# One attention and expert block: start-up reordered, first layer norms shared with ScalarE, later layer norms spread over a group

### What does this kernel compute?

```python
# x: (4, 512, 512), c: (4, 512), wmod: (512, 3072), all float32
mod = (_silu(L0_c) @ L0_wmod).reshape(4, 6, 1, -1)
sa, ca, ga, sb, cb, gb = (mod[:, 0], mod[:, 1], mod[:, 2], mod[:, 3], mod[:, 4], mod[:, 5])
ga = (2 * (ga >= 0) - 1) * jnp.maximum(jnp.abs(ga), 0.25)     # gb the same
h = _layernorm(x, axis=-1) * (1 + ca) + sa
x = x + ga * attention(h)      # 32 query heads, 8 key/value heads of 128, rotary, causal window of 128
h = _layernorm(x, axis=-1) * (1 + cb) + sb
x = x + gb * experts(h)        # base product, 8 low-rank experts of rank 16, top 2
```

### Which lines change?

The first modulation is computed as rows of 512 columns, each of the four blocks of the contraction into a column strip of the array of its own (PSUM partitions 0, 32, 64, 96), and small products with a picking matrix add the four and turn them into columns. The remaining modulation puts its four parts into the four strips and is done ahead of the last of the first projections. The first x is loaded ahead of the modulation weights, and the tables ahead of the second x. The first projection waits for each row block by itself. Of the first row blocks ScalarE modulates two; it also normalises all rows but those of batch 0. One step of the inverse root has three operations in place of four. The statistics and the inverse root of batches 2 and 3 move from the start-up into the group before the one with the layer norms, and their normalising to ScalarE, over the end of that group and the start of the next.

```diff
--- before.py
+++ after.py
...
-        mod_rows = [over(f"mod_rows{i}", room, [B, 2, D]) for i, room in enumerate(["pT_hi", "pT_lo"])]
+        mod_rows, mod2_rows_kept = over("mod_rows", "pT_hi", [P, 2, D]), over("mod2_rows_kept", "pT_lo", [P, D])
+        pick = sb("pick", [P, B])
...
-            with eng.Fori(0, HKV - 1) as G:
+            with eng.Fori(0, HKV - 2) as G:
                 emit(G, 0)
+            emit(HKV - 2, 0, norm=True)
...
+                sp.dma_start(acc[:, 0:QB, :], x_rows[:, 0:QB, :]).then_inc(x_loaded[0], 16)
                 for j in range(2):
                     sp.dma_start(wm[j][:, :, :], wmod_k[:, :, j, :]).then_inc(wm_loaded[j], 16)
-                sp.dma_start(acc[:, 0:QB, :], x_rows[:, 0:QB, :]).then_inc(x_loaded[0], 16)
...
+                sp.dma_start(tab[:, 0:2 * S + 4 * P], tables[:, 0:2 * S + 4 * P]).then_inc(tab_loaded, 16)
                 sp.dma_start(acc[:, QB:2 * QB, :], x_rows[:, QB:2 * QB, :]).then_inc(x_loaded[1], 16)
-                sp.dma_start(tab[:, 0:2 * S + 4 * P], tables[:, 0:2 * S + 4 * P]).then_inc(tab_loaded, 16)
...
-                pe.wait_ge(cT_ready, 1)
-                for j in range(2):
+                def mod_partials(j):
                     pe.wait_ge(wm_loaded[j], 16)
+                    for k in range(KT):
+                        mm = pe.matmul(p_t[32 * k:32 * k + B, j, :], cT[:, k, :], wm[j][:, k, :], start=True, stop=True)
+                    mm.then_inc(mod_rows_ready, 1)
+                def mod_columns(j):
+                    pe.wait_ge(mod_kept, j + 1)
                     for n in range(KT):
-                        for k in range(KT):
-                            at = (j * KT + n) * B
-                            mm = pe.matmul(p_o[:, at:at + B], wm[j][:, k, n * P:(n + 1) * P], cT[:, k, :],
-                                           start=(k == 0), stop=(k == KT - 1))
-                mm.then_inc(mod_ready, 1)
+                        at = (j * KT + n) * B
+                        mm = pe.matmul(p_o[:, at:at + B], mod_rows[:, j, n * P:(n + 1) * P], pick[:, :], start=True, stop=True)
+                    mm.then_inc(mod_ready, 1)
...
+                    if first and i == 0 and term == 0:
+                        pe.wait_ge(h_hi, k + 1)
...
+                    if first and i == 0 and term == 1:
+                        pe.wait_ge(h_done, k + 1)
...
-                for n in range(KT):
-                    turn_rows(n, 0, n, ring[n % 2])
-                pe.wait_ge(h_done, KT)
-                for m in range(len(PROJ) * MM):
+                pe.wait_ge(cT_ready, 1)
+                pe.wait_ge(rows_cleared, 1)
+                mod_partials(0)
+                mod_partials(1)
+                pe.wait_ge(pick_ready, 1)
+                mod_columns(0)
+                mod_columns(1)
+                for k in range(KT):
+                    turn_rows(k, 0, k, ring[k % 2])
+                for m in range((len(PROJ) - 1) * MM):
+                    n = KT + m // MM
+                    project(m, 0, ring[n % 2], n, 0, first=True)
+                pe.wait_ge(wm2_loaded, 64)
+                for k in range(KT):
+                    for i, j in enumerate(MOD2):
+                        mm = pe.matmul(p_t[32 * i:32 * i + B, 1, :], cT[:, k, :], wm[j][:, k, :], start=(k == 0), stop=(k == KT - 1))
+                mm.then_inc(mod2_rows, 1)
+                for m in range((len(PROJ) - 1) * MM, len(PROJ) * MM):
                     n = KT + m // MM
                     project(m, 0, ring[n % 2], n, 0)
-                for k in range(KT):
+                for k in range(2):
                     n = rows_at(1) + k
                     turn_rows(n, 1, k, ring[n % 2])
+                pe.wait_ge(mod2_kept, 1)
+                for k in range(KT):
+                    mm = pe.transpose(p_o[:, k * P:(k + 1) * P], mod2_rows_kept[:, k * P:(k + 1) * P], ident)
+                mm.then_inc(mod2_ready, 1)
                 scores(0, 0, 0, 0)
-                pe.wait_ge(wm2_loaded, 64)
-                for i, (j, dst) in enumerate(zip(MOD2, (p_o, p_w, p_t[:, 0, :], p_t[:, 1, :]))):
-                    for k in range(KT):
-                        mm = pe.matmul(dst[0:B, :], cT[:, k, :], wm[j][:, k, :], start=(k == 0), stop=(k == KT - 1))
-                    mm.then_inc(mod2_rows, 1)
-                for i in range(len(MOD2)):
-                    pe.wait_ge(mod2_kept, i + 1)
-                    for k in range(KT):
-                        at = (i * KT + k) * B
-                        mm = pe.transpose(p_o[:, at:at + B], mod_rows[i // 2][:, i % 2, k * P:(k + 1) * P], ident[0:B, 0:B])
-                mm.then_inc(mod2_ready, 1)
+                for k in range(2, KT):
+                    n = rows_at(1) + k
+                    turn_rows(n, 1, k, ring[n % 2])
+                turn_probs(0, start=True)
                 pe.wait_ge(mod2_copied, 3)
-                turn_probs(0, start=True)
                 pe.wait_ge(h_done, PAIR * KT)
...
+                for j in range(2):
+                    act.wait_ge(mod_rows_ready, j + 1)
+                    nc.scalar.copy(mod_rows[:, j, :], p_t[:, j, :]).then_inc(mod_kept, 1)
+                def first_modulate(k):
+                    act.wait_ge(mod_copied, 2)
+                    act.wait_ge(proj_ready, k + 1)
+                    if k == 3:
+                        act.wait_ge(h_done, 2)
+                    nc.scalar.activation(hf[1][:, :], ring[1][:, :], ACT.Identity, bias=sT[0][:, k, 0:1],
+                                         scale=gT[0][:, k, 0:1]).then_inc(act_modulated, 1)
+                def first_hi(k):
+                    if k % 2 == 0:
+                        act.wait_ge(proj_freed, k // 2 + 1)
+                    else:
+                        act.wait_ge(act_modulated, k // 2 + 1)
+                    nc.scalar.copy(hT[0][0][:, k, :], hf[k % 2][:, :]).then_inc(h_hi, 1)
+                def normalise(t):
+                    act.wait_ge(norm_ready, 1 if t < 2 * QB else 2)
+                    nc.scalar.activation(acc[:, t, :], acc[:, t, :], ACT.Identity, bias=nmr[:, t:t + 1],
+                                         scale=rstd[:, t:t + 1]).then_inc(x_normed, 1)
                 act.wait_ge(wqkv_loaded, 48)
-                for piece in qkv_hi:
+                weight_hi(qkv_hi[0])
+                weight_hi(qkv_hi[1])
+                first_modulate(1)
+                first_hi(0)
+                first_hi(1)
+                weight_hi(qkv_hi[2])
+                first_modulate(3)
+                first_hi(2)
+                first_hi(3)
+                for piece in qkv_hi[3:]:
                     weight_hi(piece)
-                for k in range(KT):
-                    rows_hi(rows_at(0) + k, k, 0, k)
                 for i in range(6):
                     if i < 5:
                         n = KT + i
                         swap_halves(n, i, i % 2, ring[n % 2])
+                    if i in (2, 3):
+                        normalise(QB + 2 * i - 4)
+                        normalise(QB + 2 * i - 3)
                     if i > 0:
                         rope_to_hi(i - 1, (i - 1) % 2, q_or_k(0, 0, i - 1))
-                for k in range(KT):
+                    if i == 4:
+                        act.wait_ge(mod2_rows, 1)
+                        nc.scalar.copy(mod2_rows_kept[:, :], p_t[:, 1, :]).then_inc(mod2_kept, 1)
+                for k in range(2):
                     rows_hi(rows_at(1) + k, KT + k, 1, k)
                 exps(0)
-                for i, src in enumerate((p_o, p_w, p_t[:, 0, :], p_t[:, 1, :])):
-                    act.wait_ge(mod2_rows, i + 1)
-                    nc.scalar.copy(mod_rows[i // 2][:, i % 2, :], src[0:B, :]).then_inc(mod2_kept, 1)
+                for k in range(2, KT):
+                    rows_hi(rows_at(1) + k, KT + k, 1, k)
                 probs_hi(0)
...
+                            if norm and b == 1 and r > 1:
+                                normalise(PAIR * QB + 2 * r - 4)
+                                normalise(PAIR * QB + 2 * r - 3)
+                            if ln and b == 0 and r < 2:
+                                normalise(PAIR * QB + 2 * r + 4)
+                                normalise(PAIR * QB + 2 * r + 5)
...
+                nc.vector.memset(p_t[:, :, :], 0.0).then_inc(rows_cleared, 1)
+                dve.wait_ge(ident_loaded, 16)
+                nc.vector.tensor_reduce(pick[:, :], ident.rearrange("p (k q) -> p q k", k=KT)[:, 0:B, :], AX.X,
+                                        ALU.add).then_inc(pick_ready, 1)
...
+                def rsqrt_step(lo, hi):
+                    a, b2, y = nwt[:, 0, lo:hi], nwt[:, 1, lo:hi], rstd[:, lo:hi]
+                    link(nc.vector.tensor_tensor(b2, y, y, ALU.mult))
+                    link(nc.vector.tensor_tensor(b2, b2, a, ALU.mult))
+                    link(nc.vector.scalar_tensor_tensor(out=y, in0=b2, scalar=1.5, in1=y, op0=ALU.add, op1=ALU.mult))
...
```

(114 more changed lines are left out.)

14 lines of the change are left out of this document (6 added, 8 removed).

### What did one profiled run look like?

The page is one execution under the profiler, slowest core; times in us unless marked ns, Lnnn a source line. Parts: engine busy times, 40 slices in busy tenths (PEclk is TensorE's granted clock), DMA queues, the critical chain, the costliest instruction groups (busy, mean ns, idle before and its releaser), DMA issues.

```text
span 1543.2 us, 23432 instructions
## 1 busy us (share of the span) xinstructions
PE 1459.2 (95%) x7376; PEld 1200.9 (78%) x7376; DVE 1082.3 (70%) x1786; ACT 794.4 (51%) x2109; POOL 818.1 (53%) x701
## 2 busy tenths in 40 slices
PE   5899999999999999998999999999999999986687
PEld 5488888888888888877788888888888888875565
DVE  6777667766776776777667767677766767777784
ACT  1355555555555555555555555555555555544231
POOL 2555455545455546456555555465554555457354
PEclk9999999999999999999999999999999999998799
DMA  9101010100101010101002010101010101110011
GB/s 354 53 28 42 27 41 27 41 27 27 41 0 48 20 41 27 41 28 41 28 1 66 3 41 27 41 27 41 27 41 27 41 27 41 55 62 1 0 55 55
DMA packets 48811, 64.09 MB, mean 42 GB/s; under 512 B 5756, under 2 KB 22268, under 8 KB 48776
## 3 DMA queue, kind: packets, MB, share of 16 engines
q1 hardware_dynamic: 48776, 63.67, 12.6%
HBM read 59.47 MB, written 4.19 MB: 41 GB/s over the span
## 4 chain that ended last, share of the span: by engine, by line
PE 69%; DVE 10%; issue 7%; POOL 6%; ACT 6%; DMA 1%; POOLq 0%; DVEq 0%; SPq 0%; ACTq 0%
PE ring L417 25%; PE p_w L545 18%; PE p_s L424 11%; PE p_o L524 4%; POOL kT_lo L1213 3%; PE p_o L533 3%; PE p_t L455 3%; POOL swap L1209 3%; ACT p_s L673 3%; DVE p_s L892 2%; DVE nmax L894 1%; ACT swap L660 1%; ACT swap L659 1%; PE ring L494 1%; DVE acc L862 1%
## 5 line engine op out<-in xcount | busy, mean ns | idle before, releaser
L417 PE MATMUL ring<-hT,wq_s_hi 128*128 128x512 f32 x1024 | 326.1, 395 | 4.4 <-DVE hT L954 3.2
L1209 POOL TENSOR_TENSOR swap<-swap,tab 128x512 f32<-128x512 f32 x129 | 167.7, 1300 | 269.3 <-ACT swap L660 269.1
L673 ACT ACTIVATE p_s<-p_s,nmax 128x128 f32<-128x128 f32 x512 | 174.5, 341 | 178.2 <-DVE nmax L894 178.2
L883 DVE TENSOR_TENSOR rot<-rot,swap 128x512 f32<-128x512 f32 x160 | 181.3, 1133 | 73.2 <-POOL swap L1209 67.9
L417 PEld LDWEIGHTS ring<-hT,wq_s_hi 128*128 128x128 f32 x1024 | 190.8, 191 | 41.1 <-DVE hT L954 3.6
L545 PE MATMUL p_w<-wo_s_hi,oT_hi 128*128 128x512 f32 x512 | 214.0, 418 | 3.1 <-DVE oT_lo L944 1.1
L545 PE MATMUL p_w<-wo_s_hi,oT_lo 128*128 128x512 f32 x512 | 202.3, 395 | 0.0
L417 PE MATMUL ring<-hT,wq_s_lo 128*128 128x512 f32 x512 | 201.9, 394 | 0.0
L545 PE MATMUL p_w<-wo_s_lo,oT_hi 128*128 128x512 f32 x512 | 201.2, 393 | 0.0
L664 ACT CAST q_hi<-rot 128x512 fp32r<-128x512 f32 x128 | 79.6, 622 | 196.0 <-DVE rot L883 195.2
L1227 POOL TENSOR_TENSOR wo_s_lo<-wo_in,wo_s_hi 128x512 fp32r<-128x512 f32 x64 | 81.4, 1292 | 169.6 <-ACT wo_s_hi L667 169.6
(11 more groups left out here) (215 smaller groups left out, 3351.6 us busy)
## 6 DMA issues: line engine op xcount, KB each, us to landing
wq_in<-in_L_attn_wq SPq DMA_DIRECT2D x16, 1024.0 KB, 5.6
wo_in<-in_L_attn_wo SPq DMA_DIRECT2D x16, 1024.0 KB, 5.3
wm<-in_L_wmod SPq DMA_DIRECT2D x6, 1024.0 KB, 13.6
acc<-in_L_attn_x SPq DMA_DIRECT2D x4, 1024.0 KB, 12.8
wk_in<-in_L_attn_wk SPq DMA_DIRECT2D x16, 256.0 KB, 5.9
wv_in<-in_L_attn_wv SPq DMA_DIRECT2D x16, 256.0 KB, 6.4
xr<-in_L_attn_x SPq DMA_DIRECT2D x4, 1024.0 KB, 6.6
out<-rot SPq DMA_DIRECT2D x8, 256.0 KB, 2.0
```

The costliest lines, as they stand in the source:

```text
L417: mm = pe.matmul(dst[:, :], lhs, hT[b_next][rhs][:, k, :], start=(at == 0), stop=(at == MM - 1))
L673: nc.scalar.activation(p_s[:, h, 0:P], p_s[:, h, 0:P], ACT.Exp, bias=nmax[:, h:h + 1], accum_out=rsum[:, h:h + 1]).then_inc(exped, 1)
L883: nc.vector.tensor_tensor(rot[par][:, :], rot[par][:, :], swap[par][:, :], ALU.add).then_inc(rope_sum, 1)
L1209: nc.gpsimd.tensor_tensor(swap[par][:, :], swap[par][:, :], sin, ALU.mult).then_inc(sin_done, 1)
```

### How fast was the old version?

| quantity | value |
|---|---|
| time, median of 3 (lowest, highest) | 1548.01 us (1546.1, 1548.27) |
| profiled execution: its own time, its span | 1544.95 us, 1543.2 us |
| TensorE matmul busy | 1459.2 us (95%) |
| VectorE busy | 1082.3 us (70%) |
| ScalarE busy | 794.4 us (51%) |
| GpSimd busy | 818.1 us (53%) |
| TensorE busy in 0 to 80 us, by slices of 10 | 3.51, 10.00, 3.40, 6.84, 8.73, 7.34, 10.00, 9.48 us |

### What happened to the run time?

Faster: a run takes 1.3% less time than it did.

| | before | after |
|---|---|---|
| median of 4 runs | 1547.05 us | 1527.62 us |
| lowest to highest | 1544.02 to 1548.27 us | 1523.49 to 1528.4 us |
| ratio of the times, 95% interval | | 0.9874, 0.9852 to 0.9897 |
| profiled execution: time, span | 1544.95, 1543.2 us | 1523.49, 1521.7 us |
| TensorE matmul busy | 1459.2 us | 1439.1 us |

The change makes the kernel 1.3% faster, by 19.4 us in the medians and by 21.5 us between the two profiled spans. The profiled execution of the changed kernel is its fastest: the other three have spans of 1525.2 to 1526.7 us at a mean granted clock of 0.980 to 0.983, where it has 0.985. So spans of one kernel differ by up to 5 us from run to run, and a difference of a few us between two kernels is read here from the place in the trace where it arises.

A forecast was written before the change was run, and what follows sets the result against it. TensorE was taken to set the time in steady groups, the start-up chain running through VectorE and poorly shaped TensorE work. From 1548 us, 20 for the start-up and 5 for the later norms came off: 1523 us, range 1513 to 1536.

The forecast's parts named there:

- First stretch: Start-up to the first projection: x loaded first and modulation reshaped start it at 20 to 22 us, 13 us gained.
- The 1 us of slower feeding: First projection in the start-up: fed block by block, its first piece runs about 1 us longer.
- Second stretch: Second modulation in the start-up: overlapping column strips cut 14 us to about 4, 10 gained; 3 us net given back.
- 20 us off the start-up: Start-up, before the first probabilities are turned: 13 - 1 + 10 - 3 = 19 us, rounded to 20 with the shorter inverse root.
- Later norms: Group with the later layer norms: 8 us removed, 3 put back by statistics and root steps in the group before: 5 us.
- The 1 us rounded up for the shorter inverse root: Start-up: the sum of 19 us was rounded to 20 with the shorter inverse root.

### Why was the prediction right in direction and range, and where one of its steps failed?

**Main cause.** The kernel is faster because its start-up is shorter: TensorE comes to the first group's first step at 57.91 us in place of 77.58. That is 19.7 us, of which the first step (one batch of a key/value head with its four query heads) gives 4.0 back; all in all the two profiled executions lie 21.5 us apart. Two things make the start-up shorter. The first projection starts at 23.33 us and not at 34.50, which needs both the load order and the modulation by rows: with x alone put back behind the modulation weights it started at 28.53 us and the kernel took 1532.46 us, with the modulation alone put back to products of 4 columns it started at 30.15 us and the kernel took 1534.72 us, where the changed kernel takes 1527.62. And the second modulation takes 3.62 us of TensorE and not 13.9: with the same products in the same strips, but one strip after the other, it took 8.77 us and the kernel 1531.03.

**First stretch.** The forecast was that the first projection would start 13 us earlier, at 20 to 22 us, less 1 us because it would then be fed one row block at a time. It started at 23.33, a gain of 11.2. The load of x came where it was expected (7.47 us), but the small products that turn the modulation rows into columns took 3.58 us, from 14.81 to 18.39, and from there to the first projection it took another 4.9 us, in which the row blocks were turned and the first of them split. The direction and the two causes were right; the term was 1.8 us too large. The 1 us of slower feeding did not show: the first projection took 5.10 us to the start of the second, and 5.28 before. The forecast counted 64 products of 4 columns; they are 32, of two instructions each, as are the 8 products that take their place, which changes none of its terms.

**Second stretch.** The forecast was 10 us gained, as the second modulation's products would overlap in four column strips, and 3 given back, as the first softmax would no longer pass under them. The strips overlapped, 3.62 us against the "about 4" of the forecast. The softmax did come into the open, with 3.26 us of idle TensorE ahead of the turning of the first probabilities. From the start of the first projection to the first turning of values the kernel before took 43.1 us and the changed one 34.6: 8.5 gained, where the terms of the forecast make 6 with the 1 us for the slower first piece. The Trainium skill, in "TensorE: Matmul & The Clock Gate", section "Measured speedup vs the span model", has three column tiles at 2.38 times the speed. Here four strips gave 13.9 / 3.62 = 3.8 times, and 13.9 / 8.77 = 1.6 times with the products of each strip done one after another.

**The step that failed: 20 us off the start-up, taken as 20 us off the kernel.** The forecast ended its sum where the first probabilities are turned and put what comes behind at nothing, as if the rest of the kernel ran as before. The first step behind it took 45.34 us in place of 41.30, so that only 15.6 us were left. With only VectorE's four small operations on the gates moved out of the start-up to a later group, that step took 42.94 us; with TensorE's pauses ahead of it filled with unused products besides, it took 42.69. So 2.4 of the 4.0 us are the gates. Of the other 1.6, taking away the slow clock of 0.50 at the head of the step freed 0.25; TensorE then waited behind GpSimd's clearing, and how the rest divides stays open. In the kernel before, 14 us of modulation products had hidden the clearing of the accumulators and let the gate operations run beside an idle GpSimd. Without them the first gate operation, on 32 elements a partition, took 3.13 us, from 57.96 to 61.09, and GpSimd's clearing ran from 57.51 to 61.06, where the same operation took 0.18 us before. The kernel before, then the changed one:

```profile
64.78 3.55 POOL L1205 MEMSET acc<- 128x2048 f32 x2
77.06 0.18 DVE L993 TENSOR_SCALAR gate_sign<-gates 128x32 f32<-128x32 f32 x1
```

```profile
57.51 3.55 POOL L1311 MEMSET acc<- 128x2048 f32 x2
57.96 3.13 DVE L1095 TENSOR_SCALAR gate_sign<-gates 128x32 f32<-128x32 f32 x1
```

The Trainium skill states in "SBUF — State Buffer", section "Who interferes with whom", that VectorE in one of its 2-port modes, which `tensor_scalar` can enter, and GpSimd contend for a shared pair of ports, that the one that issues first gets it for the whole instruction and that the other "fully blocks". The trace agrees, as the small operation ends with the clearing; it was held through both of the clearing's instructions, of 1.8 us each, and not only through the one that it met.

**Later norms.** The forecast was 8 us removed, as VectorE's normalising of batches 2 and 3 would no longer hold TensorE, and 3 put back by the statistics in the group before. Measured between the two profiles, 9.2 were removed and 4.8 put back, 4.4 net for a forecast of 5. With this part alone undone, the kernel took 1531.64 us, and its value came out otherwise: 4.2 us in the first step, since the statistics then lie open in the shortened start-up, and only 1.7 us around the layer norms. The 2.6 us of difference are TensorE's clock, which was granted at 0.93 over the first step with layer norms in the kernel before and at 1.00 in that run, after equal pauses of 2.76 and 2.77 us.

**The range.** 1513 to 1536 held the time of 1527.62 us; the forecast of 1523 lies 4.6 below it. Between the profiled executions the gain was 21.5 us where 25 were forecast: 4.0 short by the failed step, 1.8 by the first stretch and 0.6 by the later norms, 2.5 more in the second stretch and 0.5 more over the steady steps. So 6.4 us of misses met 3.0 us on the other side, and that the sum came within 5 us of the time is in part luck. The 1 us rounded up for the shorter inverse root was not found in the start-up, where the normalised rows were ready at 14.9 us and the modulation only at 18.4. What fills its place in the sum is the end of the kernel, 1.0 us shorter, and this proves nothing of the root: the same end took 168.7 to 171.6 us in the changed kernel and its six variants, and 172.0 before. The other 2 us lie between that gain and the 19.4 us of the medians, so in what varies from run to run. What sets that part was not found. One candidate was seen in the kernel with the gate operations moved and the pauses filled: there the wait of TensorE for VectorE ahead of the third projection was 3.73 us and not 1.87 as with the gate operations moved alone, the clock fell to 0.50, and the second modulation began 3.6 us later (44.90 against 41.33 us), with nothing ahead of it changed.

### What carries over to other kernels?

When work on the critical engine is shortened, look at what ran beside it for free: here clearing, gate operations and statistics had been hidden by 14 us of poorly shaped products, and 4 of the 20 us won came back, 2.4 of them as waits for the gate operations alone. A sum must be carried past the end of the change, to the first stage that is as long as before. Products with few output rows are best dealt round the column strips, each next to one in another strip, and a pause on TensorE is to be priced with the clock that follows it.

### What did the runs show of the hardware that was not expected?

- Products grouped by column strip, those of one strip ahead of those of the next, ran partly side by side: 8.77 us for 16, where 16 in one strip took 13.9 and 16 dealt round four strips 3.62.
- Equal pauses did not bring equal clocks. In the first step with layer norms, 2.76 us idle in the kernel before were followed by 0.50 from 662 to 668 us (0.93 over the step), and 2.77 us idle, with the later norms undone in the changed kernel, by 1.00. In the second such step shorter pauses, 2.48 and 2.46 us, were followed by a lowered clock in both kernels (before, then with the later norms undone):

```profile
711.50:715.40 3.90, 3.90 (x11) 2.98 (x12) 3.00 (x6) 2.89 (x10) 0.89 (x1) 0.61 0.00 0
```

```profile
697.20:701.20 4.00, 3.98 (x11) 3.13 (x12) 3.03 (x6) 2.96 (x10) 0.61 (x1) 0.59 0.00 0
```
- Ahead of the third projection, 4.01 us of idle TensorE were followed by a clock of 0.50 to 0.51 over some 3 us in both kernels in which they appeared, and 1.78 us were followed by 1.00.
- Four small VectorE operations put into a full step with layer norms went with a longer one, 48.30 and 46.71 us in two kernels where it took 44.78; a step without any edit took 46.70 and 46.64 us in two kernels and 45.3 in four, so that 1.3 us is what such a step can vary by.
